# Graph attention layer on eight cores: head chunks over all rows in place of row groups over all heads

**Profiler page.** The page is one execution under the profiler, slowest core; times in us unless marked ns, Lnnn a source line. Parts: engine busy times, 40 slices in busy tenths (PEclk is TensorE's granted clock), DMA queues, the critical chain, the costliest instruction groups (busy, mean ns, idle before and its releaser), DMA issues.

```text
span 784.9 us, 18532 instructions; the slowest of 8 cores (778.3 to 784.9 us)
## 1 busy us (share of the span) xinstructions
PE 701.3 (89%) x7012; PEld 551.5 (70%) x7012; DVE 665.0 (85%) x1523; ACT 576.3 (73%) x1170; POOL 95.7 (12%) x74
## 2 busy tenths in 40 slices
PE   1489999999999999999999999999989647689996
PEld 1156767778888888878878888788777546567742
DVE  4968368878789989999989999899988899999728
ACT  3234489878988879988788899789899954467502
POOL 3620000000000000000000000000000056655500
PEclk9999999999999999999999999999999967589999
DMA  7176423212211212221122222122111233213104
GB/s 205 67 219 187 158 86 117 69 57 80 66 59 69 68 60 66 68 86 62 64 75 69 66 68 66 60 69 65 31 48 50 82 106 95 83 56 90 46 0 161
DMA packets 24889, 64.74 MB, mean 82 GB/s; under 512 B 3024, under 2 KB 3024, under 8 KB 24800
## 3 DMA queue, kind: packets, MB, share of 16 engines
q1 hardware_dynamic: 22496, 55.16, 22.3%
q10 hardware_dynamic: 2304, 8.39, 3.7%
HBM read 61.41 MB, written 2.13 MB: 81 GB/s over the span
## 4 chain that ended last, share of the span: by engine, by line
PE 69%; DVE 14%; ACT 6%; issue 5%; DMA 4%; SPq 0%; DVEq 0%; POOL 0%; ACTq 0%
PE acc L497 24%; PE front L448 13%; PE front L450 13%; PE front L449 13%; ACT m L601 4%; PE front L443 3%; DVE wlo L908 2%; DMA x_in<-x 2%; DVE acc_sb L846 2%; DVE prod L799 1%; DVE m L781 1%; DMA a<-a 1%; PE acc L507 1%; DVE acc_sb L834 1%; DVE vals L808 1%
## 5 line engine op out<-in xcount | busy, mean ns | idle before, releaser
L601 ACT ACTIVATE m<-arow,neg_b 128x512 int8<-128x512 f32 x512 | 322.8, 711 | 1.1 <-DMA arow<-a_by_head 1.1
L497 PE MATMUL acc<-vals,m 128*128 128x130 f16 x4096 | 276.5, 226 | 41.7 <-DVE new L834 31.7
L497 PEld LDWEIGHTS acc<-vals,m 128*128 128x128 fp8e4 x4096 | 262.0, 101 | 50.9 <-issue 46.3
L448 PE MATMUL front<-whi,hT 128*128 128x384 f16 (+2 forms) x800 | 253.2, 317 | 16.8 <-DVE wlo L908 9.2
L450 PE MATMUL front<-whi,hT 128*128 128x384 f16 (+2 forms) x800 | 253.2, 317 | 0.0
L449 PE MATMUL front<-wlo,hT 128*128 128x384 f16 (+2 forms) x800 | 253.2, 316 | 0.0
L448 PEld LDWEIGHTS front<-whi,hT 128*128 128x128 f16 x800 | 78.8, 98 | 58.5 <-DVE wlo L908 13.3
L620 ACT ACTIVATE lo_part<-acc 128x260 f32<-128x260 f32 x192 | 70.4, 381 | 64.0 <-PE acc L497 40.3
L450 PEld LDWEIGHTS front<-whi,hT 128*128 128x128 f16 x800 | 78.9, 99 | 43.2 <-issue 2.7
L449 PEld LDWEIGHTS front<-wlo,hT 128*128 128x128 f16 x800 | 78.7, 98 | 36.8 <-issue 1.2
L781 DVE SCALAR_TENSOR_TENSOR m<-m,adjT 128x384 uint32<-128x384 uint32 (+1 forms) x192 | 104.4, 584 | 0.0
(11 more groups left out here) (88 smaller groups left out, 506.2 us busy)
## 6 DMA issues: line engine op xcount, KB each, us to landing
arow<-a_by_head SPq DMA_DIRECT2D x96, 256.0 KB, 3.3
x_in<-x SPq DMA_DIRECT2D x34, 512.0 KB, 4.6
m<-adj ACTq DMA_DIRECT2D x16, 512.0 KB, 4.0
acc_sb<-w_seq SPq DMA_DIRECT2D x8, 512.0 KB, 13.2
x_in<-w_out SPq DMA_DIRECT2D x3, 512.0 KB, 5.0
xn<-w_out SPq DMA_DIRECT2D x3, 512.0 KB, 4.7
out<-seq SPq DMA_DIRECT2D x3, 512.0 KB, 3.9
adjT<-w_out SPq DMA_DIRECT2D x2, 512.0 KB, 6.6
```

What stands on the lines that cost most here:

```text
L448: pe.matmul(y, left[:, 0, k, :], whi[:, k, c0:c1], start=k == 0, stop=False)
L497: i = pe.matmul(acc[:, it, m * 2 * DC:(m + 1) * 2 * DC], mask[:, j, it * P:(it + 1) * P], vals[:, u % V_SLOTS, j, m].rearrange("p x d -> p ...
L601: i = act.activation(m1[:, u % M1_SLOTS, j, :].bitcast(I8), arow[:, u % AROW_SLOTS, :], ACT.Sign, bias=neg_b[:, g % 2, h, j:j + 1], scale= ...
```

**Timings so far.**

- median of 3 runs: 786.52 us
- span of the profiled execution, slowest core: 784.9 us
- spans of the eight cores: 778.3 to 784.9 us
- TensorE matmuls busy: 701.3 us (89%)
- VectorE busy: 665.0 us (85%)
- ScalarE busy: 576.3 us (73%)
- moved by DMA: 64.74 MB, mean 82 GB/s
- share of the chain that ended last: TensorE, VectorE, ScalarE: 69%, 14%, 6%

**Reference program.**

```python
h = relu(layernorm(x))                                  # x: 4096 x 1024
seq = (h @ W_seq).reshape(N, H, DH)                     # 16 heads of 64
score1 = einsum('nhd,d->hn', seq, a1)
score2 = einsum('nhd,d->hn', seq, a2)
scores = leaky_relu(score1[:, :, None] + score2[:, None, :], 0.2)
scores = scores + (1.0 - adj)[None] * -65500.0
attn = softmax(scores, axis=-1)
hidden = einsum('hij,jhd->ihd', attn, seq).reshape(N, 1024)
out = x + elu(hidden @ W_out + b_out)
```

**Modification.** The 16 heads are cut into four chunks of 5, 4, 4 and 3. A pass projects all 32 row tiles on the columns of one chunk, and attends with the heads of the chunk before it. The first pass also makes the 16 score columns, normalizes (now on ScalarE) and turns the rows; the turned fp16 rows go to DRAM, and the later passes load them. A unit is one head over 8 tiles; a head's four units follow each other and add up in PSUM. There is one maximum for each head, over all rows. From the second pass VectorE, not ScalarE, takes the projection out of PSUM. The fp16 halves of W_out are made in the last projecting pass, kept in DRAM and loaded behind it; the 12 units of the last three heads follow behind the last projection.

```diff
-SIZES = (5, 6, 6, 6, 6, 3)
-UNITS = G * H
-COMPARE_LEAD = 3
+CH = (5, 4, 4, 3)
+COLS = (BCOL + H,) + tuple(n * DH for n in CH[1:])
+Q = NP * T
+BLK = 8
+NB = T // BLK
+UNITS = H * NB
+COMPARE_LEAD = 4
 LEAD = 2
-LAG = 4
+LAG = 3
+HT_SLOTS = 3
+X_SLOTS = 3
+ADJ_FROM = 9
+FIRST_B = 1
...
 def plan():
+    items = [[q, None] for q in range(Q)]
+    at = {}
+    for c in range(1, NP):
+        first, n = NB * H0[c - 1], NB * CH[c - 1]
+        lag = LAG if c == 1 else 0
+        for i in range(n):
+            at[first + i] = c * T + lag + i * (T - lag) // n
+            items[at[first + i]][1] = first + i
+    for u in range(NB * H0[NP - 1], UNITS):
+        at[u] = len(items)
         items.append([None, u])
...
+    compared = ahead(COMPARE_LEAD, (T - 3, T, T + 1, T + 2))
+    return items, at, compared, ahead(LEAD, (T, T + 2))
...
+    hT_d = dram("hT_by_tile", [T, P, 2 * K * P], "Internal", F16)
+    wo_d = dram("w_out_split", [P, K, 2 * D], "Internal", F16)
...
+                def store_hT(t):
+                    sp.wait_ge(lo_made, 2 * t + 2)
+                    sp.dma_start(hT_d[t], hT[:, t % HT_SLOTS].rearrange("p x k n -> p (x k n)")
+                                 ).then_inc(hT_stored[t % HT_SLOTS], 16)
+                def load_hT(q):
+                    t = q % T
+                    sp.wait_ge(hT_stored[t % HT_SLOTS], 16 * (t // HT_SLOTS + 1))
+                    sp.wait_ge(y_done, q - HT_SLOTS + 1)
...
+                def project(q):
+                    c, t = divmod(q, T)
+                    cols = COLS[c] if q >= FIRST_B else BCOL
+                    if c == 0:
+                        pe.wait_ge(lo_made, 2 * t + 2)
+                        if q == FIRST_B:
+                            pe.wait_ge(wa_lo_made, 1)
+                    else:
+                        n = sum(p % HT_SLOTS == q % HT_SLOTS for p in range(T, q))
+                        pe.wait_ge(hT_loaded[q % HT_SLOTS], 16 * (n + 1))
...
-                        if u >= (G - 1) * H:
-                            i = pe.matmul(hi_parts, ident[:], acc_sb[:, u % H, it], start=False, stop=True,
-                                          skip_group_check=True)
...
+                def norm(t):
+                    act.activation(xn[:, t % XN_SLOTS], x_in[:, t % X_SLOTS], ACT.Identity, bias=shift[:, s:s + 1],
+                                   scale=rstd[:, s:s + 1]).then_inc(xn_made, 1)
...
+                    for j in range(BLK):
+                        i = act.activation(m1[:, u % M1_SLOTS, j, :].bitcast(I8), arow[:, h % AROW_SLOTS, :], ACT.Sign,
+                                           bias=bs[:, h, b * BLK + j:b * BLK + j + 1])
...
+                def take_y(q):
+                    dve.tensor_scalar(seqs[c % 2][:, 0:CH[c], t, 0:DH],
+                                      yb[:, q % 2, 0:COLS[c]].rearrange("p (h d) -> p h d", d=DH), Y_UNSCALE, None, ALU.mult
+                                      ).then_inc(y_taken, 1)
...
+                def tops():
+                    dve.wait_ge(b_taken, T)
+                    dve.tensor_reduce(top[:], bs[:], AX_X, ALU.max).then_inc(top_made, 1)
...
-                def merge(u):
-                def rescale(u):
```

More of the change, by code:

```diff
@@ L40 @@
 Y_UNSCALE = 1.0 / (X_SCALE * W_SCALE)
-SIZES = (5, 6, 6, 6, 6, 3)
[L45 to L48, removed]
-UNITS = G * H
-COMPARE_LEAD = 3
-LEAD = 2
[L52 to L57, removed]
-LAG = 4
+CH = (5, 4, 4, 3)
+NP = len(CH)
+H0 = tuple(sum(CH[:c]) for c in range(NP))
@@ L59 @@
+CHUNK = tuple(c for c in range(NP) for _ in range(CH[c]))
+BCOL = CH[0] * DH
+COLS = (BCOL + H,) + tuple(n * DH for n in CH[1:])
[4 more added lines that the diff above has]
+COMPARE_LEAD = 4
+LEAD = 2
+M1_SLOTS, M0_SLOTS, V_SLOTS = COMPARE_LEAD + 1, LEAD + 1, LEAD + 1
+AROW_SLOTS = 2
+LAG = 3
+HT_SLOTS = 3
+X_SLOTS = 3
+XN_SLOTS = 2
 ADJ_CHUNK = 2
 ADJ_SLOTS = 3
[L61 to L69, removed]
+ADJ_CHUNKS = T // ADJ_CHUNK
@@ L73 @@
+ADJ_FROM = 9
+WA_SLOTS = 3
+FIRST_B = 1
 PIECES = [(t, 0, D) for t in range(IT - 1)] + [(IT - 1, c, c + BANK) for c in range(0, D, BANK)]
 def plan():
[L83 to L96, removed]
@@ L101, in ahead @@
-    def ahead(lead):
+    def ahead(lead, early):
         made = [[] for _ in items]
         for u in range(UNITS):
-            g = u // H
-            first = ready[NC * (FIRST[g] + SIZES[g])]
-            made[max(at[u - lead] if u >= lead else at[0] - lead + u, first)].append(u)
-        return made
-    return items, ahead(COMPARE_LEAD), ahead(LEAD)
-ITEMS, COMPARED, MADE = plan()
-TAIL = next(i for i, (chunk, _) in enumerate(ITEMS) if chunk is None and all(c is None for c, _ in ITEMS[i:]))
@@ new lines, with head_ended, pair_turned @@
+ITEMS, AT, COMPARED, MADE = plan()
+TAIL = Q
+ADJ_AT = tuple(ADJ_FROM + n * (T - 2 - ADJ_FROM) // ADJ_CHUNKS for n in range(ADJ_CHUNKS))
+W_AT = {T + 2 + 2 * k: (2, k) for k in range(K)}
+W_AT |= {2 * T + 2 + k: (3, k) for k in range(K)}
+W_AT |= {2 * T + 12 + 2 * k: (4, k) for k in range(K)}
+W_AT |= {1 + k: (1, k) for k in range(K)}
+F_AT = {T: 0} | {c * T + IT + 3: c for c in range(1, NP)}
+def head_ended(u):
+    return u // NB if u is not None and u % NB == NB - 1 else None
+def pair_turned(h):
+    return h // 2 - 1 if h >= 2 and h % 2 == 0 else None
@@ L204, in build_program @@
[L204 to L211, removed]
@@ new lines, in build_program @@
+        acc_f = acc_sb[:].rearrange("p s h t m d -> p (s h t m d)")
+        diff = acc_f[:, 0:H * T].rearrange("p (h t) -> p h t", h=H)
+        seq_xf = seq_x[:].rearrange("p h t d -> p (h t d)")
+        wo = seq_xf[:, 0:K * D].bitcast(F16).rearrange("p (k x d) -> p k x d", k=K, x=2)
+        bias = seq_xf[:, K * D:(K + 1) * D]
+        own = (seq_xf[:, (K + 1) * D:(K + 2) * D], seq_yf[:, 6 * D:7 * D])
+        y_sb, e_sb, r_sb = (seq_yf[:, n * 2 * D:(n + 1) * 2 * D].rearrange("p (s d) -> p s d", s=2) for n in range(3))
@@ L237, in build_program @@
+        w_loaded = [sem(f"w_loaded{k}") for k in range(K)]
+        w_rest = [sem(f"w_rest{k}") for k in range(K)]
+        w_later, a12_loaded = sem("w_later"), sem("a12_loaded")
         whi_made, wlo_made = sem("whi_made"), sem("wlo_made")
@@ L376, in _ @@
-                sp.wait_ge(vals_made, 2 * H * (G - 1))
-                sp.dma_start(bias, b_out.partition_broadcast(P)).then_inc(bias_loaded, 16)
+                    sp.dma_start(w_stage[:, k, 0:BCOL], w_seq[k * P:(k + 1) * P, 0:BCOL]).then_inc(w_loaded[k], 16)
+                sp.dma_start(a12[:, 0, :], a1.partition_broadcast(P)).then_inc(a12_loaded, 16)
+                sp.dma_start(a12[:, 1, :], a2.partition_broadcast(P)).then_inc(a12_loaded, 16)
+                load_x(2)
+                for k in range(K):
+                    sp.dma_start(w_stage[:, k, BCOL:D], w_seq[k * P:(k + 1) * P, BCOL:D]).then_inc(w_rest[k], 16)
+                    if k in (2, 4, 6):
+                        load_x(2 + k // 2)
@@ new lines, in _ @@
+                for n, (q, u) in enumerate(ITEMS):
+                    if q is not None and q < T:
+                        store_hT(q)
+                        if q + 6 < T:
+                            load_x(q + 6)
+                        for i in range(ADJ_CHUNKS):
+                            if ADJ_AT[i] == q:
+                                load_adj(i)
+                        if q == 7:
+                            load_arow(0)
+                    if q is not None and T <= q + 2 < Q:
+                        load_hT(q + 2)
+                    for v in COMPARED[n]:
+                        if v % NB == 0 and v // NB + 1 < H:
+                            load_arow(v // NB + 1)
+                    if n in (T, 2 * T):
+                        load_w_later(1 + n // T)
+                    c, k = W_AT.get(n + 1, (0, 0))
+                    if c == 4:
+                        load_w_out(k)
+                    c, k = W_AT.get(n, (0, 0))
+                    if c == 4:
+                        store_w_out(k)
+                    if n == TAIL:
+                        sp.wait_ge(prod_made, products_of(NP - 2))
+                        sp.wait_ge(wo_stored, 16 * K)
+                        for k in range(K):
+                            sp.dma_start(wo[:, k].rearrange("p x d -> p (x d)"), wo_d[:, k, :]).then_inc(wo_loaded, 16)
+                        sp.dma_start(bias, b_out.partition_broadcast(P)).then_inc(bias_loaded, 16)
@@ new lines, in project @@
+                def project(q):
[6 more added lines that the diff above has]
+                    else:
+                        n = sum(p % HT_SLOTS == q % HT_SLOTS for p in range(T, q))
+                        pe.wait_ge(hT_loaded[q % HT_SLOTS], 16 * (n + 1))
+                        if t == 0:
+                            pe.wait_ge(wlo_made, K * (c + 1))
+                    if 2 <= q < T + 2:
+                        pe.wait_ge(b_taken, q - 1)
+                    elif q >= T + 2:
+                        pe.wait_ge(y_taken, q - T - 1)
@@ L466, in project, with project_b0 @@
```

(177 more changed lines are left out.)

859 lines of the change are left out of this document (357 added, 502 removed).

**Outcome.** New time over old: 0.9724, so faster.

The changed kernel takes 764.4 us (median of 4 runs, 762.47 to 767.9) against 786.42 us: ratio 0.9724, 95% interval 0.9693 to 0.9754, so faster by 2.8%. The profiled execution of the changed kernel spans 760.8 us on its slowest core.

What follows compares the result with a forecast made beforehand. It took matmul columns on TensorE to bound the kernel before between 260 and 400 us. Start 40 us, first pass 155, three attention passes 435, tail 60 and 50 gave 740; plus 5 for late loads, 745 us, range 722 to 780.

Steps and rivals of the forecast that it cites:

- The floor is about 655 us of TensorE: Whole changed kernel: projection 338 us, mask matmuls 239, turns 28, out-projection and other turns about 45 set TensorE's minimum.
- the change drops 32 us of additions: On TensorE: the 128 matmuls that add the running sum, 32 us, are no longer needed.
- Merging and rescaling mostly isn't on TensorE's path: On VectorE: the change drops its merging and rescaling, which was said to be mostly off TensorE's path.
- The start: Before the second tile: it waits for the weights' score columns, which need all of w_seq; about 40 us.
- The first pass: First projection of the tiles: DMA at about 290 GB/s makes 21 tiles 5 us each; 155 us, ending near 195.
- The way to slower that was named: First pass: eight cores get only 200 GB/s each, 46 MB take 230 us, end near 800 us; slower 0.10.
- The three passes: Passes with attention: projection 229 us, mask matmuls 194 us and 12 us for ScalarE; 435 us, to 630.
- The 12 us allowed for ScalarE's masks: Beginning of the second pass: ScalarE must make four units of masks, 8 x 0.63 us each; 12 us.
- The extra 5 us for late loads of turned rows: Added to the 740 us total: 5 us for loads of turned rows (hT) that come late.
- The end: Behind the last projection: 12 units with ScalarE's value halves 60 us; last out-projection, waits and output 50 us.

**Why the prediction was right about the time and wrong about a cause.**

**The main cause of the measured gain.** The change shortens what stands behind the last projection, from 174.0 to 109.0 us, and lengthens the way to it, from 611 to 652 us; the gain is what is left. The largest piece of the shorter end that a run isolates is GpSimd's. The kernel before ended behind its last projection with GpSimd splitting W_out into halves, 16 operations of 2.1 to 2.6 us, while VectorE, which set the pace there (busy 87.0 of 91 us), read two SBUF operands in most of its own work. Its merges took 1.33 us in the median in place of 0.487, TensorE idled, and its granted clock averaged 0.74. Cutting that split to 16 of 1024 columns, and nothing else, took the kernel before to 765.7 us, 21.0 us less; the whole change gives 764.4 us, and that the two are so close is chance. Sixteen operations of that kind on GpSimd, whose results nobody waits for, put into the end of the changed kernel, cost it 11.3 us. The change makes W_out's halves on ScalarE and VectorE while TensorE projects, and GpSimd does nothing at the end.

**The change is more than that, and its two sides nearly cancel.** The end is 65 us shorter, the way to it 41 us longer. Of the 65 us, the split is 21; with the split, VectorE's merging and TensorE's adding left out of the kernel before together, it took 28.5 us less, and its end was still 149 us, 40 us longer than the changed kernel's. In that end TensorE waited 37.0 us, in 20 waits, for VectorE to take a unit's sums out of PSUM, and between the waits, at a lower granted clock (0.90 over that end against 0.95), its mask matmuls took 58.6 us against 46.1. The changed kernel, whose heads stay in PSUM over all rows, has one such wait of 1.3 us, but waits 8.0 us for the halves of W_out to be loaded back. These come to about the 40 us; no run isolated them, so this part is read from the traces and not shown. Of the 41 us lost on the way, three places are named below: the start, the first pass and the loads of W_out.

**"The floor is about 655 us of TensorE; the change drops 32 us of additions."** The terms add up to 650 us, and the work was counted rightly (TensorE was busy 679.7 us in the changed kernel, part of them at the lower clock), but the 32 us were not a saving: leaving the additions out of the kernel before gave 3.2 us. Part of them stood in the stretch to 702 us that VectorE paced, and behind the last projection TensorE waited for VectorE instead, 53.5 us in place of 38.8. Busy time on the engine that bounds the middle of a kernel was carried over to an end where another engine bounds it.

**"Merging and rescaling mostly isn't on TensorE's path."** It held for most of the 81 us that these operations are busy, not for the end: leaving them out gave 9.4 us. What failed is the account of where the gain comes from: the prediction read no row of the last 174 us of the kernel before, where VectorE set the pace for the first 91, and it never named GpSimd, whose split of W_out is worth 21 us. The total came inside the range, 19 us above the forecast, because the prediction counted the changed kernel's stages directly; the gain was 22 us where 41 were forecast.

**The start, forecast 40 us.** The second tile began to be projected at 46.2 us. TensorE waited 15.3 us for the score columns: by the trace, GpSimd made eight products of 2.3 to 2.5 us for them, three and then five, with 6.7 us between in which it waited for VectorE to empty a slot. 6 us over.

**The first pass, forecast 155 us, bound by DMA.** It took 158.8 us. TensorE's pace is 4.29 us a tile, 133 us for 31. DMA moved 258 GB/s at a share of 0.81. With the adjacency loads cut to an eighth, the later tiles fell from up to 7.07 us to 4.29 to 4.62 us, the pass to 149.9 us and the kernel by 10.1 us. So DMA bytes are part of the cause, 9 of the 26 us above TensorE's pace; the other 17 us stay open, and that the total came within 4 us is partly luck. The forecast's own terms, 21 tiles at 5 us and 10 at 4.3, come to 148 us and not 155. The Trainium skill, page "HBM Reference", section "Specifications (TRN2)", gives about 358 GB/s for each core when both of a pair are streaming. By that figure the forecast's 30 MB in 21 tiles would be, as an estimate, 4.0 us a tile, under TensorE's 4.29, and nothing would be lost. The first pass didn't reach that figure: it moved 258 GB/s, 306 in the busiest slice of 19 us, and the measurement decides. The way to slower that was named, 200 GB/s in the first pass, did not come; by its own terms it would have added 75 us to 745, so 820 and not 800 us.

**The three passes, forecast 435 us.** They took 447 us to the last projection. The paces held. Some 7 us of the difference are in the third pass, where each row block of W_out was loaded one item ahead of its use: the loads took 7.0 us in the median, an item about 4.5. Loading them two items ahead brought that pass from 152.4 to 145.0 us. The 12 us allowed for ScalarE's masks at the beginning of the second pass were right in size: it took 170.0 us, with paces that sum to about 158. The reason is not shown. From 205 to 220 us TensorE was busy 10.3 of 15 us and the granted clock was 0.80, and the longest wait there, 4.7 us, was for VectorE to take a projection out of PSUM behind its maximum, exponent and value work. The extra 5 us for late loads of turned rows were not found: the profile has no wait of TensorE's matmuls for them.

**The end, forecast 110 us** (60 + 50), measured 109 us. That it holds is partly luck: the forecast had ScalarE set its pace, but TensorE was busy 58.1 of the 66 us from 661 to 727, ScalarE 42.1. Nor did the forecast have the 8.0 us that TensorE waits there for the halves of W_out.

In sum, 745 us plus 6 (start), 4 (first pass), 12 (passes), minus 1 (end) and minus 5 (loads that were not late) is 761 us, the profiled span; the median of the runs is 764.4.

**What to carry to other kernels.**

Read the duration of one and the same instruction in two stretches before counting its cost: a median that goes from 487 to 1332 ns names a neighbour, not the instruction. Work given to GpSimd because it "has time" was paid here by VectorE's operations with two SBUF operands: 21.0 us where VectorE set the pace, 11.3 us where it had some room. And split a total at the same event in both kernels: the spans differ by 24 us here, 65 won at the end and 41 lost on the way to it. The late W_out loads held 7 us of their stage, the adjacency loads beside the row traffic 10 us of the time, and by the trace the products for the score columns most of a 15 us wait.

**What the runs showed of the hardware.**

The clock followed the gaps: behind the last projection of the kernel before TensorE was busy 55.9 of 91 us and its granted clock averaged 0.74; at the beginning of the second pass of the changed kernel, behind a gap of 4.7 us, matmuls of 256 columns went at 0.213 us each, the lower of the two levels (1.2 GHz), against 0.109 us at the higher (2.4 GHz). Beside GpSimd's two-input operations VectorE's merge took up to 2350 ns in place of 487, and a VectorE operation with one operand in PSUM and one in SBUF did not stretch (taking a unit's sums: 413 ns in that stretch, 421 ns from 60 to 611 us). With merges left out, the masks became longer in their place (128 words: 985 to 1336 ns). In the first pass of the changed kernel eight cores each moved 257 to 265 GB/s with mixed reads and writes, and 306 GB/s was the most in one 19 us slice. Where the halves of W_out are loaded back, a core of the changed kernel with GpSimd kept busy moved 330 GB/s over 13 us (648 to 661 us), at a DMA share of 0.98.
